# The rows of every weight transfer stored in another order in memory

**Profile.** How to read it: one execution, slowest core, us unless ns; L and a number is a source line. 1 busy time by engine, 2 the same in 40 slices (tenths; PEclk the granted TensorE clock), 3 DMA queues, 4 the chain that set the end, 5 groups by cost and what they waited for, 6 DMA issues and landing times.

```text
span 414.1 us, 4579 instructions; the slowest of 8 cores (412.7 to 414.1 us)
## 1 busy us (share of the span) xinstructions
PE 380.1 (92%) x1806; PEld 321.7 (78%) x1806; DVE 331.6 (80%) x254; ACT 275.1 (66%) x240; POOL 53.3 (13%) x37
## 2 busy tenths in 40 slices
PE   0769589999989999999998999999999998899997
PEld 0547279987969998997886998989987766587886
DVE  2568778777797986888979698688778998798896
ACT  3566665655657675758866575875967885667774
POOL 3888860000000001001110000200000000000000
PEclk9998779999999999999998999999999999999999
DMA  8999999999999999999999999999999999999990
GB/s 227 314 335 333 329 327 348 342 346 335 334 344 330 348 350 337 344 348 333 322 330 346 346 348 337 347 345 337 346 319 341 337 348 327 342 344 345 344 305 26
DMA packets 18430, 135.45 MB, mean 327 GB/s; under 512 B 2421, under 2 KB 2822, under 8 KB 5990
## 3 DMA queue, kind: packets, MB, share of 16 engines
q1 hardware_dynamic: 17486, 134.19, 95.9%
q0 software_dynamic: 896, 0.92, 1.0%
q10 hardware_dynamic: 28, 0.05, 0.0%
HBM read 135.03 MB, written 0.13 MB: 326 GB/s over the span
## 4 chain that ended last, share of the span: by engine, by line
PE 56%; DMA 28%; DVE 8%; ACT 6%; issue 1%; SPq 0%; ACTq 0%; DVEq 0%
PE ps L643 53%; DMA raw<-stream 28%; DVE w_lo L564 6%; ACT w_hi L450 5%; PE ps L594 1%; DVE xT_hi L481 1%; DVE x L492 1%; PE ps L601 1%; ACT xT_hi L388 1%; ACT wfh L397 0%; PE ps L705 0%; PE ps L765 0%; PE ps L698 0%; PE ps L615 0%; DVE x L509 0%
## 5 line engine op out<-in xcount | busy, mean ns | idle before, releaser
L564 DVE TENSOR_TENSOR w_lo<-raw,w_hi 128x2624 fp32r<-128x2624 f32 (+11 forms) x163 | 291.8, 1828 | 70.2 <-ACT w_hi L450 67.4
L450 ACT CAST w_hi<-raw 128x2624 fp32r<-128x2624 f32 (+11 forms) x163 | 243.8, 1530 | 95.0 <-DMA raw<-stream 92.9
L643 PE MATMUL ps<-w_hi,xT_hi 128*128 128x438 f32 (+3 forms) x252 | 60.4, 374 | 1.1 <-ACT w_hi L450 1.1
L643 PE MATMUL ps<-w_lo,xT_hi 128*128 128x438 f32 (+3 forms) x252 | 58.4, 365 | 1.4 <-DVE w_lo L564 1.4
L643 PE MATMUL ps<-w_hi,x0T_hi 128*128 128x512 f32 (+4 forms) x194 | 57.2, 372 | 0.9 <-ACT w_hi L450 0.9
L643 PE MATMUL ps<-w_hi,xT_lo 128*128 128x438 f32 (+3 forms) x252 | 58.0, 364 | 0.0
L643 PE MATMUL ps<-w_hi,x0T_lo 128*128 128x512 f32 (+4 forms) x194 | 56.3, 367 | 0.0
L643 PE MATMUL ps<-w_lo,x0T_hi 128*128 128x512 f32 (+4 forms) x194 | 50.3, 371 | 1.7 <-DVE w_lo L564 1.7
L643 PEld LDWEIGHTS ps<-w_lo,xT_hi 128*128 128x128 f32 (+1 forms) x252 | 45.7, 188 | 6.2 <-DVE w_lo L564 3.6
L643 PEld LDWEIGHTS ps<-w_hi,xT_hi 128*128 128x128 f32 (+1 forms) x252 | 45.6, 192 | 6.1 <-issue 2.1
L643 PEld LDWEIGHTS ps<-w_hi,xT_lo 128*128 128x128 f32 (+1 forms) x252 | 47.0, 191 | 2.8
(11 more groups left out here) (73 smaller groups left out, 170.7 us busy)
## 6 DMA issues: line engine op xcount, KB each, us to landing
raw<-stream SPq DMA_DIRECT2D x60, 1312.0 KB
raw<-stream SPq DMA_DIRECT2D x27, 1024.0 KB
raw<-stream SPq DMA_DIRECT2D x6, 1313.0 KB
raw<-stream SPq DMA_DIRECT2D x4, 1280.0 KB
raw<-stream SPq DMA_DIRECT2D x8, 512.0 KB, 16.2
raw<-stream SPq DMA_DIRECT2D x3, 656.0 KB
raw<-stream SPq DMA_DIRECT2D x2, 867.0 KB
raw<-stream SPq DMA_DIRECT2D x4, 352.0 KB, 14.7
```

Of the source, the lines that this page charges most:

```text
L450: nc.scalar.copy(slot(w_hi, i, a, b), slot(raw, i, a, b)).then_inc(s_hi, 1)
L564: nc.vector.tensor_tensor(slot(w_lo, i, a, b), slot(raw, i, a, b), slot(w_hi, i, a, b), ALU.subtract).then_inc(s_lo, 1)
L643: return nc.tensor.matmul(ps[:, ph.bank0 + c, 0:n], st[where, pos, :], moving[where, a:a + n], start=start, stop=stop, skip_group_check=ph ...
```

**Timings so far.**

| what | value |
| --- | --- |
| time, median of 3 runs | 423.98 us (415.24 to 424.75) |
| the profiled execution's own time | 416.57 us |
| its span | 414.1 us (the 8 cores: 412.7 to 414.1) |
| PE busy | 380.1 us (92%) |
| DVE busy | 331.6 us (80%) |
| ACT busy | 275.1 us (66%) |
| queue q1, which carries the weights | 17486 packets, 134.19 MB, 95.9% of 16 engines |
| HBM read | 135.03 MB, 326 GB/s over the span |
| chain that ended last | PE 56%, DMA 28%, DVE 8%, ACT 6% |

**Task.**

```python
x = x0 = jnp.concatenate([u, it, num_vec, cat_vec], axis=-1)   # (1024, 2624)
for i in range(4):
    x = x0 * (x @ Wc[i] + bc[i]) + x
h = jax.nn.relu(x0 @ W0 + b0)
for i in range(3):
    h = jax.nn.relu(h @ Wh[i] + bh[i])
return jax.nn.sigmoid(jnp.concatenate([x, h], axis=-1) @ Wf + bf)
```

**Modification.** The host stores the rows of each transfer in another order: row p goes to place 32 (p mod 4) + p / 4 (whole division). The load's source pattern undoes it: it walks u = 0 to 31 outside and v = 0 to 3 inside, and reads place 32 v + u for partition 4 u + v. The same bytes go to the same partitions, in transfers of the same sizes, issued in the same order.

```diff
+RUNS = 32
...
                 for a, b in ph.transfers(t):
-                    src = stream[AT_STREAM[i] + P * a:AT_STREAM[i] + P * b].rearrange("(p c) -> p c", p=P)
+                    src = stream[AT_STREAM[i] + P * a:AT_STREAM[i] + P * b].rearrange("(v u c) -> u v c", u=RUNS, v=P // RUNS)
                     sp.dma_start(slot(raw, i, a, b), src).then_inc(loaded(i, a)[0], 16)
...
-        blocks += [tile[:, a:b].reshape(-1) for a, b in ph.transfers(t)]
+        turned = tile.reshape(RUNS, P // RUNS, -1).transpose(1, 0, 2).reshape(P, -1)
+        blocks += [turned[:, a:b].reshape(-1) for a, b in ph.transfers(t)]
```

**Predicted.** The prediction took the memory stream to bound the kernel, with TensorE close behind. From the profiled 416.6 us, a 2% faster stream saves 8 us, TensorE gives back about half, so 4 us less: 412 us, range 402 to 421 us.

**After the run.** Change in run time: +0.32%.

The changed kernel takes 416.72 us (median of 13 runs), the kernel before 415.24 us in the same series (13 runs). The ratio is 1.0032 with a 95% interval of 1.0016 to 1.0047: slower by 0.3%, some 1.3 us.

What follows compares the result with a forecast made beforehand.

Steps and rivals of the forecast that it cites:

- the 2% itself: Stream of all weight loads: rate assumed to rise 2%, so 134.19 MB take 387 instead of 395 us, 8 us less.
- a difference of 336 against 341 GB/s: Stretch from 300 to 400 us, many loads with 8 KB rows: its lower rate hinted at a small dependence on addresses.
- The second step: TensorE, nearly as long as the stream, would give back about half the 8 us as queue waits for slots.
- A PE that the profile shows busy for 98 us in 100: Between 100 and 400 us, PE busy 96 to 98 us in 100: TensorE taken as close behind the memory stream.
- the 93 us that ScalarE waited for loads: ScalarE, first to touch a loaded tile, waits 92.9 us for loads; only 16.7 us of that reaches PE.
- the start of the sum: The profiled execution's 416.6 us, from which the expected 4 us were taken to reach 412 us.
- engines that collide: Weight loads dealt differently to 16 DMA engines: 320 GB/s, 24 us more, kernel 440 us; slower by over 2%: 0.15.

**Why the prediction was wrong.**

**The main cause: the stream of weights did not get faster.** The forecast was 412 us, from a stream whose rate rises by 2% because the rows that the DMA engines read together lie closer. From 60 to 300 us the weights came at 342.1 GB/s in the changed kernel and at 340.6 and 341.5 GB/s in two executions of the kernel before (means over the eight cores). That is 0.2 to 0.4%, no more than twice what lies between the two executions of one kernel, and the time went the other way: 0.3% longer. With nearly a third of TensorE's products left out, both orders of the rows gave 342.1 GB/s. The order does act on single packets, a little: those of 10496 bytes took 490 ns on average in the trace of the changed kernel and 493 to 495 ns in those of before, and on the slowest core the weight queue's share fell from 95.9 to 95.2%. But the engines then stood idle between packets for the time they had won. So the time of one engine's packet is not what limits the eight streams together. What does, no run here shows, nor which rows the engines read at one time. "HBM Reference", section "Specifications (TRN2)", of the Trainium skill says that two cores share one memory stack and get about 358 GB/s each when both stream; the 337 to 343 GB/s measured here from 60 to 300 us are 4 to 6% below that figure.

**The step that failed** is the 2% itself. It was taken from a difference of 336 against 341 GB/s between two stretches of the kernel before, laid to rows of exactly 8 KB and read as a sign that addresses matter. The order was changed and the difference stayed: over the eight cores 335.1 GB/s from 300 to 400 us against 342.1 GB/s from 60 to 300 us. And rows of 8 KB are not slow. The last stretch of the kernel before, cut finer (core 2):

```profile
300.00:320.00 20.00, 20.00 (x110) 16.58 (x108) 16.25 (x14) 13.81 (x13) 0.00 (x0) 1.00 1.00 329
320.00:340.00 20.00, 19.15 (x87) 14.77 (x88) 18.96 (x17) 16.01 (x19) 0.00 (x0) 1.00 1.00 345
340.00:380.00 40.00, 36.61 (x164) 28.18 (x163) 34.62 (x37) 26.60 (x29) 0.00 (x0) 1.00 1.00 340
380.00:400.00 20.00, 20.00 (x90) 15.87 (x89) 18.03 (x25) 14.38 (x21) 0.00 (x0) 1.00 0.99 326
```

From 320 to 340 us, where packets of 8192 bytes carry 99% of the bytes, the rate is 345 GB/s on this core (339.5 and 344.6 GB/s over the eight cores in two executions). The largest loss is from 380 to 400 us, at 326 GB/s, where packets of 4096 bytes and less carry about 80% of the bytes. That points to short rows and not to their place in memory, though no run changed the length of the rows there. TensorE's load is not the reason: with the products left out PE is busy only 85 of these last 100 us, and the rate is still 337.0 GB/s.

**The second step, that TensorE would give back half of a faster stream, was wrong as well**, though it had nothing to act on. With 1.9% of the bytes not loaded and TensorE's work unchanged, the kernel before fell by 6.6 us of a possible 7.5 us (ratio 0.9844 [0.9812, 0.9875]), on a chip on which it takes 420.75 us. With nearly a third of TensorE's products left out and all bytes loaded it fell by only 0.2%. A PE that the profile shows busy for 98 us in 100 was thus not the limit here: the ends of matmuls are modelled, and the 93 us that ScalarE waited for loads were the truer sign.

A smaller error is the start of the sum, the profiled execution's 416.6 us: the median of the kernel before is 415.24 us. And 416.6 less 4 is 412.6, not 412.

**The 1.3 us that were added** were in no term of the sum. The prediction saw a danger in the pattern of three dimensions, but as engines that collide and a stream at 320 GB/s, 440 us in all; that did not happen. Two small costs did:

- The cores drift apart. With the new order the slowest core ends 2.0 to 2.2 us after the mean, in three kernels and on more than one chip, and 1.0 to 1.4 us after it with the old. The pattern of three dimensions with the rows in their old order leaves that at 1.4 us over 8 executions, which against the 2.2 us of the changed kernel is only just outside chance. The metric is the slowest core, so this costs about 1 us with the rate unchanged. Why the order does this is open. The two cores of a pair end 2.1 us apart instead of 1.1, but cores of different pairs also end 1.8 us apart instead of 1.1, so the drift is not clearly one within pairs. That a pair shares its memory is again the statement of the Trainium skill, "HBM Reference", section "Specifications (TRN2)", and not shown by these runs.
- The mean core ends about 0.5 us later (412.14 against 411.63 us), and 0.8 us later with the pattern alone and the rows in their old order (and small gaps between them). Where it loses them is not shown. It may be the start: an issue takes 535 ns instead of 328, and the first tile reaches ScalarE at 10.75 us instead of 9.9 to 10.0 (mean of the cores). With the first seven loads put back, in an otherwise changed kernel on the other chip, the mean core ended at 417.10 us where the kernel before had 417.23 us. But with TensorE's products left out the first tile was 0.65 us late too, and the mean core only 0.1 us. And by 20 us the changed kernel had loaded as many bytes as the kernel before (5.15 MB against 5.13 and 5.18). It may also be the stretch from 300 to 320 us. There the changed kernel loaded at 325 GB/s and the one with the pattern alone at 322, against 335 in both executions of before (means of the eight cores), which is worth 0.6 to 0.7 us; without the products it was 335 against 331. Of the changed kernel (core 1), then of the pattern alone (core 2):

```profile
300.00:320.00 20.00, 20.00 (x108) 16.68 (x107) 15.59 (x13) 12.74 (x12) 0.00 (x0) 1.00 0.93 312
```

```profile
300.00:320.00 20.00, 20.00 (x106) 16.91 (x106) 16.97 (x14) 12.27 (x13) 0.00 (x0) 1.00 0.92 312
```

Together, about 1 us and 0.5 us, they make the measured 0.3% within its uncertainty. With the first seven loads put back the ratio was 1.0019 [0.9999, 1.0039], so the part of each is known only roughly.

**What to carry to other kernels.**

A higher or lower DMA busy share is not a rate: compare GB/s over the same stretch, and expect nothing from shorter packets where eight cores stream together and the rate does not move. To learn what a faster stream would be worth, leave out a known per cent of the bytes; to learn whether a busy TensorE binds, leave out some of its products. Each takes one run and says more than the busy shares. With the slowest core as the metric, look at the spans of all cores over many executions: a change can leave every rate alone and still cost a fraction of a per cent through their spread.

**What the runs showed of the hardware that was not expected.**

- A source pattern of three dimensions lengthens the issue of a load on SyncE's queue from 328 to 535 ns, in the changed order and in the old order with gaps alike. From 60 to 300 us the rate did not suffer from it (342.1 and 340.8 GB/s against 340.6 and 341.5), and SyncE's queue still waited 313.5 us for free slots.
- 128 rows of 10.5 KB stored in the order of the partitions, or with every fourth row side by side, stream at the same rate to within 0.5%.
- Two chips run the same kernel at 415.3 and 420.75 us, both with granted clocks near 0.98. The stream shows a difference: 341 GB/s from 60 to 300 us on the first, and on the second 339 GB/s with the new order from the eighth load on and 337 GB/s with 1.9% of the bytes left out. The kernel before has no trace on the second chip.
